# Eight weight loads placed at other frequencies of the products stage

**Profiler page.** One profiled execution on the slowest core, in us unless ns is written; L12 is line 12 of the kernel. 1 busy time (PEld: TensorE's weight loads), 2 busy tenths in 40 slices (PEclk: granted clock), 3 DMA queues, 4 the chain that ended last, 5 costly groups with the idle time before them and its releaser, 6 DMA issues.

```text
span 281.5 us, 4248 instructions; the slowest of 8 cores (277.6 to 281.5 us)
## 1 busy us (share of the span) xinstructions
PE 264.8 (94%) x1520; PEld 231.3 (82%) x1520; DVE 201.7 (72%) x441; ACT 147.5 (52%) x265; POOL 86.1 (31%) x93
## 2 busy tenths in 40 slices
PE   8588999999999999999989999999999999999971
PEld 7577999997888888887768888888887888888970
DVE  1965777844436655965864969786999859998883
ACT  2355788875337743646745442648242753332362
POOL 2236666702647427020000027100084100390300
PEclk9999999999888899999999999999999999999997
DMA  5884446003776625265310040220300300003202
GB/s 117 225 210 92 128 137 139 32 0 107 208 235 193 187 79 152 105 184 153 103 50 0 0 149 2 74 76 2 144 5 2 112 0 0 3 1 112 77 0 75
DMA packets 18697, 25.84 MB, mean 92 GB/s; under 512 B 2036, under 2 KB 11892, under 8 KB 18676
## 3 DMA queue, kind: packets, MB, share of 16 engines
q1 hardware_dynamic: 18532, 25.44, 31.5%
q10 hardware_dynamic: 144, 0.13, 0.1%
HBM read 19.27 MB, written 6.29 MB: 91 GB/s over the span
## 4 chain that ended last, share of the span: by engine, by line
PE 62%; DVE 14%; DMA 9%; ACT 7%; issue 4%; SPq 2%; POOL 1%; DVEq 0%; ACTq 0%; POOLq 0%
PE gl_gate L1536 19%; PE gl_gate L1574 11%; PE gl_work L1536 9%; PE gl_work L482 5%; PE gl_work L1574 4%; DMA gl_spectra_in<-products_f 4%; DMA tr_x<-xT 3%; PE gl_work L496 3%; PE gl_gate L482 2%; PE gl_gate L463 2%; DMA x<-xT 2%; PE gl_work L463 1%; DVE gl_u L1381 1%; DVE gl_x L1484 1%; PE gl_work L1770 1%
## 5 line engine op out<-in xcount | busy, mean ns | idle before, releaser
L752 POOL TENSOR_TENSOR hf_low<-spectra,hf_high 128x512 fp32r<-128x512 f32 x14 | 19.2, 1376 | 25.2 <-ACT hf_high L939 25.1
L918 POOL TENSOR_TENSOR gl_rstd<-gl_moments,gl_eps 128x4 f32<-128x4 f32 x3 | 1.7, 555 | 82.6 <-DVE gl_moments L1393 82.6
L323 POOL TENSOR_TENSOR tr_taps_low<-tr_taps,tr_taps_high 128x512 fp32r<-128x512 f32 (+1 forms) x11 | 17.1, 1558 | 13.8 <-DVE tr_taps_high L423 13.8
L379 DVE TENSOR_TENSOR taps_spectrum_low<-gl_work,taps_spectrum_high 128x448 fp32r<-128x448 f32 x24 | 14.8, 622 | 6.8 <-ACT taps_spectrum_high L343 6.7
L939 ACT ACTIVATE hf_high<-spectra 128x512 fp32r<-128x512 f32 x14 | 8.8, 630 | 20.5 <-PE gl_gate L1574 20.5
L1536 PE MATMUL gl_gate<-x_high,w_hh_high 128*128 128x512 f32 (+1 forms) x46 | 17.9, 389 | 0.0
L1536 PE MATMUL gl_gate<-gl_nmp_high,w_ih_high 128*128 128x512 f32 (+1 forms) x46 | 17.8, 386 | 0.0
L1536 PE MATMUL gl_gate<-gl_xc_high,w_ih_high 128*128 128x512 f32 (+1 forms) x46 | 17.6, 382 | 0.1
L1536 PE MATMUL gl_gate<-x_low,w_hh_high 128*128 128x512 f32 (+1 forms) x46 | 17.6, 382 | 0.0
L1536 PE MATMUL gl_gate<-x_high,w_hh_low 128*128 128x512 f32 (+1 forms) x46 | 17.5, 381 | 0.0
L1536 PE MATMUL gl_gate<-gl_nmp_high,w_ih_low 128*128 128x512 f32 (+1 forms) x46 | 17.5, 381 | 0.0
(11 more groups left out here) (336 smaller groups left out, 891.0 us busy)
## 6 DMA issues: line engine op xcount, KB each, us to landing
products_f<-yf_out SPq DMA_DIRECT2D x16, 256.0 KB, 2.6
gl_spectra_in<-products_f SPq DMA_DIRECT2D x6, 512.0 KB, 4.2
tr_taps<-taps SPq DMA_DIRECT2D x7, 384.0 KB, 4.6
tr_taps<-taps SPq DMA_DIRECT2D x8, 256.0 KB, 3.9
tr_x<-xT SPq DMA_DIRECT2D x8, 256.0 KB, 4.5
x<-xT SPq DMA_DIRECT2D x4, 512.0 KB, 5.2
w_ih_raw<-w_ihT SPq DMA_DIRECT2D x4, 384.0 KB, 4.5
out<-gl_res SPq DMA_DIRECT2D x3, 512.0 KB, 2.9
```

The source lines that it names most:

```text
L323: pool.tensor_tensor(taps_low_in[q % 2][:, cut], taps_in[q % 2][:, cut], taps_high_in[:, cut].bitcast(F32), ALU.subtract).then_inc(s_il, 1)
L379: dve.tensor_tensor(weights_of(1, g), transformed(g), weights_of(0, g).bitcast(F32), ALU.subtract).then_inc(s_tl, 1)
L752: engine.tensor_tensor(hf[f % 2][1], spectra[:, :, 2 * f:2 * f + 2, :], hf[f % 2][0].bitcast(F32), ALU.subtract).then_inc(done, 1)
```

**Timings so far.**

| what | us |
|---|---|
| time, median of 3 (lowest to highest) | 282.29 (280.35 to 282.96) |
| the profiled execution, its own time | 283.34 |
| its span (slowest core) | 281.5 |
| TensorE matmul busy | 264.8 (94%) |
| VectorE / ScalarE / GpSimd busy | 201.7 / 147.5 / 86.1 |

**Task.**

```python
h = relu(bn1(conv1d(xc, conv1_w)))            # xc = x transposed
x_conv = relu(bn2(conv1d(h, conv2_w, 17 taps)) + xc)
s = x @ w_se.T + b_se
A = exp(-squared_distance(s)) * adj
x_nmp = A @ relu(x @ w_msg.T + b_msg)
gi = concat(x_conv, x_nmp) @ w_ih.T + b_ih
gh = x @ w_hh.T + b_hh
r, z = sigmoid(gi_r + gh_r), sigmoid(gi_z + gh_z)
x = layernorm(x + (1 - z) * tanh(gi_n + r * gh_n) + z * x)
out = layernorm(x + adj @ (x @ weight) + bias)
```

**Patch.** The load behind the store of frequency f was piece f, for f from 0 to 7. Now a table gives the piece: none at 2 and 6, and two behind the stores of 8 and 9. Pieces: 0 is `w_msg` (256 KB), 1 and 2 `w_hh`, 3 to 6 `w_ih` (384 KB each), 7 `w_1` (256 KB). The turns at which pieces are split stay.

| f | 0 | 1 | 2 | 3 | 4 | 5 | 6 | 7 | 8 | 9 |
|---|---|---|---|---|---|---|---|---|---|---|
| piece before | 0 | 1 | 2 | 3 | 4 | 5 | 6 | 7 | - | - |
| piece now | 0 | 1 | - | 2 | 3 | 4 | - | 5 | 7 | 6 |

```diff
         pieces += [("w_1", slice(0, KT))]
+        loads = {0: 0, 1: 1, 3: 2, 4: 3, 5: 4, 7: 5, 8: 7, 9: 6}
         turns = {6: (0,), 7: (1, 2), 8: (3,), 9: (4,), 10: (5,), 11: (7,), 12: (6,)}
...
-                if f < len(pieces):
-                    name, part = pieces[f]
+                if f in loads:
+                    name, part = pieces[loads[f]]
                     src = sources[name].rearrange("(k p) m -> p k m", p=P)[:, part]
-                    if f == W_1:
+                    if loads[f] == W_1:
                         sp.wait_ge(s_wl, split_after[W_MSG] + 1)
-                    sp.dma_start(raw(f), src).then_inc(s_load[f], 16)
+                    sp.dma_start(raw(loads[f]), src).then_inc(s_load[loads[f]], 16)
```

**Forecast.** TensorE was taken to bound the products stage, at 0.81 of its clock. To 282.3 us came +1.0 for the stand at the mean of `w_1` and zero for the clock: 283.3 us, range 280.6 to 285.4.

**Effect.** Change in run time: +1.5%.

| | time, us, median (lowest to highest) | ratio to before |
|---|---|---|
| before | 282.62 (4 executions, 280.35 to 312.48) | |
| after | 286.37 (4 executions, 282.70 to 304.01) | 1.0149, 95% interval 1.0100 to 1.0198 |

The medians are over all executions; the ratio and its interval leave out the disturbed ones (the highest of each row), and the plain medians of the other three, 285.90 and 282.29, stand 1.3% apart, inside that interval. The change makes the kernel about 1.5% slower. The profiled execution took 286.83, with a span of 285.0 on its slowest core, core 6; in the one of before core 4 was the slowest.

What follows compares the result with a forecast made beforehand.

Steps and rivals of the forecast that it cites:

- the other seven loads move nothing: Products stage: seven weight pieces land before the turn that splits them, so moving them frees nothing on TensorE by itself.
- make TensorE stand at its mean: Mean of `w_1`, between two frequencies: load issued at 92.7, there at 97.5, wanted at 96.47; main term, +1.0 us.
- the traffic's clock would give and take nothing: Products stage: two frequencies without a load could gain at most 1.2, but traffic lasts two frequencies longer; put at zero.
- The way to slower: `w_1` queued behind x lands at 98.7, a stand of 2.2, low clock up to 1.2 more: 285.7 us; slower by over 1%, 0.16.

**Why the prediction was wrong.**

The main cause is shown: `w_1`, the one weight piece whose load TensorE itself waits for (it makes the mean of `w_1` behind the products of frequency 10), was moved one frequency later than it could bear. With the loads as changed and the mean made one frequency later (the splits around it with it), the kernel took 282.05, 1.0019 of before (0.9990 to 1.0048); with only `w_1` moved in the kernel before, it took 285.80, 1.0114 of it (1.0057 to 1.0172). The change as a whole took 286.37, 1.0149 of it.

- **That the other seven loads move nothing** was right to a third of a per cent: with `w_1` back in its old place and the others spread, the kernel took 282.39, 1.0035 of before (1.0005 to 1.0065).
- **That `w_1` would go out behind the store of frequency 8 and make TensorE stand at its mean, on the path that sets the end,** was right in kind. The step that failed is its size: "with its own landing time of 4.8 it is there at 97.5", so a stand of 1.0. The stand was 0.7 to 4.2 on the eight cores, 4.2 on the slowest. A stand is the landing time less the time from issue to use, and both were off. The landing time was one core's, for a load issued ahead of the 512 KB of x; behind them, and beside another weight load, it took 3.8 to 7.4. How much of that is x, the other load or the traffic of the other cores stays open: with x issued behind `w_1` it took 3.2 to 5.7 in one execution. The time from issue to use was forecast as 96.47 - 92.7 = 3.8 and was 94.35 - 91.14 = 3.2 on the slowest core, since the forecast used an execution at a lower clock, in which a frequency took 3.15 instead of 2.80.
- **A term was missing: what a stand does to the clock.** On the five of the eight cores that stood longest in the change, 2.3 to 4.2, the clock fell to 0.50, the lower level of 1.2 GHz: on two of them late in the stand, on three up to 1.2 us after TensorE had gone on. It stayed there for about 3 to 7 us. The cores that stood 0.7 to 2.1 kept 1.00. On the slowest core it took 6.8 from the start of the mean to the end of the next 12 products, where the kernel before, at the full clock, took 4.3: 2.5 us. Worked out so, that core lost 4.2 + 2.5 = 6.7. The kernel lost about 4: the metric is the slowest core, and another one was the slowest before (core 4 with a span of 281.5, where core 6 had 278.7). In a run with the stand filled with 14 matmuls the clock stayed at 1.00 on all cores, but the fill itself costs every core 3.1 and the time did not fall (286.54). So the 2.5 is read from rows and not from a time. The spans agree with it: from the mean to the end, cores that fell to 0.50 took 185.8 in the median, cores that did not 183.4.
- **That the traffic's clock would give and take nothing** came out, but not for the reason given. The forecast weighed 0.81 as a price of the crowded DMA engines and let a gain and a loss of 1.2 cancel. The unchanged kernel, profiled again, ran the stretch from 69 to 94 at 1.00 on all eight cores, with a DMA share of 0.84 on its slowest core; in the first profile the slowest had 0.85 of the clock at a share of 0.75. With `w_1` alone moved, and the other seven loads at their old frequencies, the clock was 1.00 there as well. So the old order does not by itself bring the low clock, and there was nothing for the spread to lift. Whether the low clock of the first profile belonged to that execution or to its chip stays open.
- **The way to slower**, a landing of 6.0 behind x and 285.7 us, came within 0.7, in part by luck: its stand of 2.2 was right in kind, but its other 1.2 was for a low clock that lasts longer with the loads, which no run showed. It got a small chance, and the range ended at 285.4, below it, because the landing time was taken as a property of the load and not of its place.

**What to carry to other kernels.**

Before a load is moved later, take two numbers for each piece: the time from its issue to its first use on the engine that sets the end, and the slowest landing over all cores; here 5.8 and 5.6 at the full clock, which left nothing to give, and one frequency of 2.8 was taken. Look for the piece that the busiest engine waits for itself: seven pieces could move for a third of a per cent, and the eighth made nearly the whole result. Before a low clock is made a term of a sum, profile the same kernel twice.

**What the runs showed that was not expected.**

- Equal loads of 256 KB to the same buffer, from the same queue, landed in 2.9 to 7.5 us, and cores of one execution differed by up to 3.6 (3.8 to 7.4 in the change).
- After stands of TensorE of 2.3 to 4.2 us five of eight cores fell to half the clock, three of them only when TensorE was busy again. The clock came back some us later (on the slowest core TensorE went on at 98.57, and the clock was 1.00 again by 104).
- The granted clock of one and the same kernel was 0.85 in one execution and 1.00 in another, over 25 us of full load, while the times of the two lay within 0.6% (283.34 and 281.76).
